# Taking out 21 products of zeros on TensorE, behind the six opening ones, in a one-core RWKV block

### Which function is being tuned?

```python
def _block(x, state, ...):
    xa = _ln(x, ln1_w, ln1_b)
    sx = shifted(xa) - xa                                   # token shift
    xxx = tanh((xa + sx * maa_x) @ maa_w1)                  # low-rank mixers, 5 of them
    xm = xa[:, :, None] + sx[:, :, None] * (maa_stack + einsum(xxx, maa_w2))
    xk, xw, xv, xr, xg = (xm[:, :, j] for j in range(5))
    w = exp(-exp(time_decay + tanh(xw @ td_w1) @ td_w2))
    r, k, v, g = xr @ Wr.T, xk @ Wk.T, xv @ Wv.T, silu(xg @ Wg.T)
    # recurrence over the 256 tokens: out = r (u k v + s);  s = k v + w s
    x1 = x + group_norm(out) * g @ Wo.T
    xc = _ln(x1, ln2_w, ln2_b)
    sx2 = shifted(xc) - xc
    rr = sigmoid((xc + sx2 * ffn_maa_r) @ Wfr.T)
    kk = square(relu((xc + sx2 * ffn_maa_k) @ Wfk.T))
    return x1 + rr * (kk @ Wfv.T)
```

### Which lines change?

Six calls of `keep_clock` are taken out of TensorE's list, three among the calls of sequence 0 and three among the last calls of sequence 3. The six opening products stay. No wait, no signal and no other product changes.

```diff
             keep_clock(WARM_UP)
             state_transposes()
             tr1(0)
-            keep_clock(2)
             lora_in_direct(0)
             lora_in(0)
             lora_in_g(0)
             lora_out(0, 0)
-            keep_clock(2)
             lora_out(0, 1)
             td_in_(0)
-            keep_clock(1)
             td_out(0)
             project_v(0)
...
             unblock_rstd(3)
-            keep_clock(4, pv[:, 1])
             out_product(3)
-            keep_clock(6, pv[:, 1])
             tr2(3)
-            keep_clock(6, pv[:, 1])
             ffn_k(3)
             ffn_r(3)
             ffn_v(3)
```

### What does the profiler show before the change?

One profiled execution on the slowest core, in us unless ns is written; L12 is line 12 of the kernel. 1 busy time (PEld: TensorE's weight loads), 2 busy tenths in 40 slices (PEclk: granted clock), 3 DMA queues, 4 the chain that ended last, 5 costly groups with the idle time before them and its releaser, 6 DMA issues. The chain is left out here.

```text
span 150.1 us, 2352 instructions
## 1 busy us (share of the span) xinstructions
PE 139.2 (93%) x842; PEld 103.1 (69%) x842; DVE 116.4 (78%) x212; ACT 75.9 (51%) x171; POOL 86.5 (58%) x93
## 2 busy tenths in 40 slices
PE   6889999999999999999999999999997868998990
PEld 5567678867885676765877778478875445786770
DVE  0359968999977999999999979688989981544603
ACT  3465558316464575446877323984654615306040
POOL 4204441989999668998466668960599970300000
PEclk9999999999999999999999999999999999999998
DMA  4999000000000000000000000020000010010002
GB/s 117 351 307 348 32 4 2 0 0 2 0 4 0 0 4 0 2 0 0 0 4 0 0 0 0 0 74 0 0 2 0 4 70 0 0 70 0 4 0 70
DMA packets 6835, 5.53 MB, mean 37 GB/s; under 512 B 1828, under 2 KB 6564, under 8 KB 6824
## 3 DMA queue, kind: packets, MB, share of 16 engines
q1 hardware_dynamic: 6528, 5.29, 10.9%
q10 hardware_dynamic: 296, 0.09, 0.4%
HBM read 4.33 MB, written 1.05 MB: 36 GB/s over the span
## 5 line engine op out<-in xcount | busy, mean ns | idle before, releaser
L282 POOL TENSOR_TENSOR rec<-rec,r_sb 128x512 f32<-128x512 f32 x32 | 40.6, 1289 | 6.2 <-DVE rec L772 3.8
L772 DVE TENSOR_TENSOR_SCAN rec<-decay,pv 128x512 f32<-128x512 f32 x32 | 38.0, 1207 | 0.4
L261 POOL TENSOR_TENSOR xm<-xm,xa 128x512 f32<-128x512 f32 x19 | 22.3, 1188 | 6.2 <-DVE xm L732 4.1
L764 DVE TENSOR_TENSOR pv<-pv,k_sb 128x510 f32<-128x510 f32 x32 | 21.4, 686 | 2.9 <-ACT pv L469 2.7
L1220 PE MATMUL pv<-v_hi,spread_r 128*128 128x512 f32 x32 | 16.5, 517 | 1.0 <-DVE rec L772 0.9
L1052 PE MATMUL pv<-blank 128*128 128x256 f32 x54 | 15.5, 437 | 1.1 <-POOL minus_half L308 1.1
L1052 PEld LDWEIGHTS pv<-blank 128*128 128x128 f32 x54 | 11.4, 221 | 3.4 <-POOL minus_half L308 1.1
L732 DVE SCALAR_TENSOR_TENSOR xm<-pa,vec_sb,sx 128x256 f32<-128x256 f32 x32 | 13.4, 472 | 0.5 <-PE pa L1126 0.5
L1220 PE MATMUL pv<-v_lo,spread_r 128*128 128x512 f32 x32 | 12.7, 396 | 0.0
L469 ACT ACTIVATE pv<-s 128x2 f32<-128x2 f32 x32 | 5.4, 173 | 14.1 <-PE pv L1220 13.8
L1126 PE MATMUL pa<-lora,w_sb 32*128 32x256 f32 x64 | 9.1, 400 | 0.4 <-ACT lora L424 0.3
(11 more groups left out here) (137 smaller groups left out, 282.2 us busy)
## 6 DMA issues: line engine op xcount, KB each, us to landing
out<-y_sb SPq DMA_DIRECT2D x3, 256.0 KB, 2.1
x_sb<-in_x SPq DMA_DIRECT2D x2, 256.0 KB, 3.9
x_sb<-in_x SPq DMA_DIRECT2D x1, 512.0 KB, 5.3
w_sb<-in_w SPq DMA_DIRECT2D x1, 256.0 KB, 3.9
Wv_sb<-in_Wv SPq DMA_DIRECT2D x1, 256.0 KB, 4.3
Wk_sb<-in_Wk SPq DMA_DIRECT2D x1, 256.0 KB, 4.5
Wr_sb<-in_Wr SPq DMA_DIRECT2D x1, 256.0 KB, 4.1
Wg_sb<-in_Wg SPq DMA_DIRECT2D x1, 256.0 KB, 4.3
```

The lines of the kernel that those rows point to most:

```text
L261: nc.gpsimd.tensor_tensor(xm[j][:, n % 2], xm[j][:, n % 2], xa[:, n % 2, :, 1:L + 1], ALU.add).then_inc(xm_ready[j], 1)
L282: nc.gpsimd.tensor_tensor(rec[:, b % 2, c], rec[:, b % 2, c], r_b, ALU.mult).then_inc(p_ready, 1)
L764: nc.vector.tensor_tensor(v_c, v_c, k_b, ALU.mult).then_inc(a_ready, 1)
L772: nc.vector.tensor_tensor_scan(rec[:, b % 2, c].rearrange("p q t -> p (q t)"), decay[:, b % 2, c // G].rearrange("p q t -> p (q t)"), valu ...
```

### What were the times without the change?

| what | value |
|---|---|
| time, median of 3 runs | 151.62 us (151.46 to 151.70) |
| the profiled execution | 151.99 us, span 150.1 us |
| TensorE matmuls busy | 139.2 us, 93% of the span |
| VectorE busy | 116.4 us, 78% |
| GpSimd busy | 86.5 us, 58% |
| ScalarE busy | 75.9 us, 51% |
| products of zeros, MATMUL records | 54 records, 15.5 us busy |
| mean granted TensorE clock | 0.997 |

### What was predicted before the run?

It took the end's path, one sequence's chain through TensorE, VectorE and ScalarE, to be slowed by a falling clock: 151.62 + 2.8 (end) - 0.3 (sequence 0) = about 154.1 us, range 151.2 to 156.2.

### What happened to the run time?

New time over old: 1.0191, so slower.

The kernel became slower. Its median over four executions is 156.75 us (153.51, 155.43, 158.07 and 158.25 us), against 151.61 us before (151.46 to 151.70). The ratio is 1.0191 with a 95% interval of 1.0155 to 1.0227. The ratios in this document leave out every execution that is more than 1.5% above the fastest one of its kernel, here the two over 158 us. In absolute numbers the ratio is about 154.5 us (151.61 x 1.0191). The kernel after is not only slower but also spreads over 4.7 us, where the kernel before spread over 0.24 us beside it.

What follows compares the result with a forecast made beforehand.

Steps and rivals of the forecast that it cites:

- The zeros at the end hold nothing back: End, one sequence left: the products of zeros only fill waits for VectorE, so taking them out saves nothing directly.
- The clock falls at the end: TensorE from 134.3 to 140.8 us, only 0.66 us of transposes: clock falls, later products start slow, about +2.8 us.
- Sequence 0 wins 0.35 us: Sequence 0, hidden decay tile ready at 16.54 us, product starting at 16.95: about 0.35 us comes back without the zeros.
- Sequence 0 loses nothing in the likeliest case: Sequence 0, TensorE idle from 8.0 to 9.35 us: a possible clock fall, another 2 us, was left out of the sum.

### Why was the prediction right in its direction and cause, and where it fell short?

**The main cause.** Without the products of zeros TensorE's granted clock falls from 2.4 to 1.2 GHz in the sparse stretches at both ends of the kernel, and the real products behind them, which lie on the path, take up to twice their time. In the profiled execution after, the clock was 0.50 from about 133.4 to 147.0 us, and the first feed-forward product took 3.78 us in place of 1.99. A variant that keeps all 21 products at their places but streams 32 columns each in place of 256 took 155.14 us, against 151.62 us for the kernel before and 157.51 us for the kernel without the 21. So instructions in the gaps are not enough; how much work they make counts. At the start the clock falls only in some executions, and those with a fall at both ends make up the times above 157 us.

**The zeros at the end hold nothing back: right.** The prediction read that the transposes and the feed-forward products still waited for VectorE behind the zeros. With the zeros gone, those waits only became longer (3.09 and 2.76 us), and no real product started earlier for it.

**The clock falls at the end: right, but its size depends on where it falls.** The prediction had the clock fall between the output product and the feed-forward products and counted 2.8 us: 1.7 us for the first feed-forward product, most of as much again for the second, something for the transposes, less an early recovery. The profiled execution lost 3.68 us: 1.79 us in the first feed-forward product, 0.91 us in the second, 0.46 us in the transposes, and 0.52 us in the attention output product, for which the prediction had no term and inside which the clock fell. In two other traces the clock fell only with the transposes, as predicted, and the end lost less than was counted: 1.96 us in an execution of the full change, and 1.91 us with only the 16 products at the end taken out. The first feed-forward product cost 1.79 and 1.51 us there, but the second only 0.18 us and nothing, since the clock came back sooner: that term was the one set too high. With only the four zeros ahead of the output product taken out, that product took 3.65 in place of 1.99 us in one execution. With the 16 at the end taken out the kernel took 155.04 us against 151.80 us, of which the clock explains 1.91 us in the one trace. The Trainium skill, in "TensorE: Matmul & The Clock Gate", section "HAM oscillation — how this bites in real kernels", describes matmuls that come in bursts between waits and find the clock low after each wait. The end of this kernel agrees in part: the transposes and the first feed-forward product, behind 3.09 and 2.76 us of idle time, began at 0.50, but the output product, behind 1.75 us, began at 1.00 and the clock fell during it.

**Sequence 0 wins 0.35 us: wrong.** The step took the decay tile (complete at 16.54 us) for the last thing that its product waits on, and so put the delay to 16.95 us down to the product of zeros ahead of it. The product's call in the code has a second wait: VectorE's mixing step must have read the PSUM bank that it writes. In the trace after, without the zeros, the product still starts 0.41 us behind the tile (16.31 and 16.72 us), and its idle time ends with that VectorE step. The 0.23 us by which everything there was earlier was there at 4.20 us already, when the first input had landed (before: 4.44 us). Nothing was won.

**Sequence 0 loses nothing in the likeliest case: wrong.** The prediction named a fall of the clock there, worth another 2 us, and left it out of its sum. It comes in many executions. With only the five products of sequence 0 taken out, ten executions had a mean of 153.92 us against 151.95 us, close to the 2 us that were named, and reached 157.69 us; seven of the ten had a mean clock below 0.99. In one of 155.65 us the clock fell at 9 to 10 us and again at 16 to 17 us, the value projection took 3.78 in place of 1.97 us, and the first scan's operand came 3.7 us late. Added to the end's loss this gives the executions above 157 us. The range up to 156.2 us holds the compared 154.5 us, but not the 156.75 us that is the median of all four executions. That 154.1 us was forecast and 154.5 us compared is therefore in part luck: the gain that did not come, the output product that was not counted and the second feed-forward product that was counted too high partly cancel, and the executions with a fall in sequence 0 are not in the 154.5 us.

**Adding up.** The mean over all executions rises by 1.97 us with the opening's five taken out and by 3.03 us with the end's sixteen, together 5.00 us. With all 21 it rises by 4.72 us in one set (156.31 against 151.59 us) and by 5.65 us in the other (157.18 against 151.53 us, without one execution of the kernel before at 163.54 us with a mean clock of 0.855, which has no trace). So the runs show no sign that the two ends depend on each other.

Not all of it is the clock of TensorE. In two of the eight traces, of 154.69 us with the end's sixteen taken out and of 158.84 us with all 21, a token shift of VectorE near 50 us took 2.49 and 2.48 us in place of 1.25 us, at a granted clock of 1.00, and all behind it came 1.2 us later. It is no effect that the change is known to have: the kernel before has five of 19 executions 0.9 to 1.1 us above its median, though no trace shows that they have the same cause. What also stays open is why the clock falls in a given execution or not: the full change fell at 133.4 us in one trace, and at 9.7, 16.5 and 142.8 us in another, and nothing in the program differs between them. With the four zeros ahead of the output product taken out, an execution of 155.10 us had the same mean clock, 0.989, as one of 152.81 us; it has no trace.

### What carries over to other kernels?

Filler is not useless work if it holds the clock: before removing filler, look whether the stretches that it fills are followed by real products on the path, and price those at twice their length. Check every stretch where the chain hops between engines, the start as well as the end, and time such a variant in many executions, since one profile may show the falls in one place only. To tell whether a product waited for a filler ahead of it, list all the waits of its call in the code; the operand that is easiest to see is not always the last.

### What did the hardware show that was not expected?

The clock fell behind shorter and less empty stretches than I had thought: in the kernel after, behind an idle time of only 1.75 us, and in sequence 0 behind 1.38 us of idle time that followed the short transposes. It does not do so in every execution: in another trace of the kernel after it did not fall behind an idle time of 1.76 us at the same place, and the output product took 1.99 us. The slow products are dense work, and the clock came back during them, in the kernel after at 147.0 us, 5.5 us after the first feed-forward product had begun. In all six traces with a fall at the end it was back before the last feed-forward product, and the end had lost between 1.65 and 3.68 us.

A second engine has a step of uneven length. VectorE's token shift of 128x512 elements took 0.67 to 0.69 us when GpSimd had nothing under way. Near 48 us, where it started 0.7 us before the end of one GpSimd product, it took 1.25 us in the kernel before, and the next GpSimd product, `rk`, took 1.73 us. In the two traces in which it took 2.49 and 2.48 us, `rk` took 1.29 and 1.26 us: there the two seem to have run in the other order. No run changed either of them, so this is argued from the lengths and not shown.

The column of the granted clock does not show the slow opening. In the kernel before it reads 1.00 from the first microsecond on, while the twelve opening records took 5.15 us and the same twelve at the end 2.75 us. The first record of the clock in that trace stands at 5.80 us, and in the other seven at 4.3 to 7.1 us; what the column shows ahead of it is not measured. There only the lengths tell which level the products ran at.
